# Attention with an adjacency mask: the eighth step's mask moved ahead of the turning, and the buffers of the bounced chunks arranged anew

## The edit

- In the last step of each tile (s % 8 == 7) VectorE masks, takes the chunk's maximum, the row maximum and its negative before it makes the residual of the turned chunk and flips the odd one. In the other steps the order stays.
- The parts of a bounced chunk are made 12 steps after its scores and no longer 13, so in odd steps; its product stays at 14. GpSimd makes the residual ahead of its addition to the diagonal.
- The parts of bounced chunks have two slots, so ScalarE waits for the product before the last. The raw tile that comes back from DRAM has one slot in place of two, so the transfer back of a chunk waits for the residual of the chunk before it.
- The residual rows (the layer's input, then its sum and output) have one slot in place of two. A tile's rows are loaded only after the tile before is stored; the store is issued ahead of the transfer back in the same turn, and the normalisation moves from the fourth step of a tile to the third.

```diff
@@ -728,7 +728,7 @@
     B = P // Q
     Z = 4
     BY_PE, BY_DMA = 0, 1
-    PE_AV, DMA_FLIP, DMA_PARTS, DMA_AV = 10, 8, 13, 14
+    PE_AV, DMA_FLIP, DMA_PARTS, DMA_AV = 10, 8, 12, 14
 
     with ExitStack() as ctx:
         def sb(name, shape, dt):
@@ -744,15 +744,15 @@
         pm = sb("pm", [P, NC + 1, CH], F32)
         bias = sb("bias", [P, 2, CH], BF16)
         turned = sb("turned", [P, 2, CH], F32R)
-        flip = sb("flip_parts", [P, 2, CH], F32R)
-        flip_raw = sb("flip_raw", [P, 2, CH], F32)
+        flip = sb("flip_parts", [P, 2, 2, CH], F32R)
+        flip_raw = sb("flip_raw", [P, CH], F32)
         q = sb("q", [P, FT, 2, 2 * P], F32R)
         strip = sb("strip", [P, (2 * NC - 1) * P], BF16)
         mx, sums = sb("mx", [P, 2, NC], F32), sb("sums", [P, 2, NC], F32)
         mrow, nmax = sb("mrow", [P, 2, 1], F32), sb("nmax", [P, 2, 1], F32)
         rsum, rinv = sb("rsum", [P, 2, 1], F32), sb("rinv", [P, 2, 1], F32)
         tick = sb("tick_att", [P, 1], F32)
-        rows = sb("rows_att", [P, 2, D], F32)
+        rows = sb("rows_att", [P, D], F32)
         stats, mv = sb("stats_att", [P, 2, 6], F32), sb("mv_att", [P, 2, 2], F32)
         veps, rstd = sb("veps_att", [P, 2, 1], F32), sb("rstd_att", [P, 2, 1], F32)
         scoreP = [ps(f"scoreP{i}") for i in range(4)]
...
@@ -838,8 +838,7 @@
                 if s8 < NC - EARLY:
                     sp.dma_start(adj[:, 8 + 2 * s8:10 + 2 * s8, :], x1T_dram[EARLY + s8, :, :]
                                  .rearrange("p (f n) -> p f n", f=FT)).then_inc(xt_in[s8], 16)
-            for n in range(2):
-                x1_load(n, n)
+            x1_load(0, 0)
             for s8 in range(4, 8):
                 if s8 - 4 < NC - EARLY:
                     sp.wait_ge(xt_lo, s8 - 3)
@@ -847,7 +846,7 @@
 
             def store(n, s):
                 sp.wait_ge(fin_ready, n + 1)
-                sp.dma_start(out[ds(n, 1), :, :].rearrange("o p n -> (o p) n"), rows[:, s, :])\
+                sp.dma_start(out[ds(n, 1), :, :].rearrange("o p n -> (o p) n"), rows[:, :])\
                     .then_inc(out_sent[s], 16)
 
             def bounce_out(k, j):
@@ -859,35 +858,37 @@
             def bounce_in(k, j, turnover):
 
                 i = PPB * k + j
-                if not is_static(k) or i >= 2:
-                    sp.wait_ge(flipped_lo, i - 1)
+                if not is_static(k) or i >= 1:
+                    sp.wait_ge(flipped_lo, i)
                 sp.wait_ge(z_out[j % Z], 16 * (PPB // Z * k + j // Z + 1))
                 for b in range(Q):
                     if turnover and b == Q - 1:
                         sp.wait_ge(out_sent[j // 4], 16 * k)
-                    sp.dma_start(flip_raw[b * B:(b + 1) * B, j % 2, :].rearrange("k (a e) -> k a e", a=Q),
+                    sp.dma_start(flip_raw[b * B:(b + 1) * B, :].rearrange("k (a e) -> k a e", a=Q),
                                  z_dram[j % Z, :, :].rearrange("(a k) (b e) -> b k a e", a=Q, b=Q)[b])\
-                        .then_inc(z_back[j % 2], 16)
+                        .then_inc(z_back, 16)
 
             def eight(k):
                 for j in range(PPB):
                     i = PPB * k + j
-                    turnover = j in (2, 6) and (not is_static(k) or k >= 1)
+                    turnover = j in (1, 5) and (not is_static(k) or k >= 1)
                     bounce_out(k, j)
                     if not is_static(k) or 1 <= i < PAIRS - PPB + 1:
                         sp.wait_ge(weighted, 2 * i)
                         adj_load(i + PPB - 1, (j - 1) % PPB)
+                    if turnover:
+                        store(2 * k - 2 + j // 4, j // 4)
                     bounce_in(k, j, turnover)
                     if turnover:
-                        x1_load(2 * k + j // 4, j // 4)
-                    if j in (1, 5) and (not is_static(k) or k >= 1):
-                        store(2 * k - 2 + j // 4, j // 4)
+                        x1_load(2 * k - 1 + j // 4, 1 - j // 4)
 
             eight(0)
             with sp.Fori(1, NT // 2 - 1) as k:
                 eight(k)
             eight(NT // 2 - 1)
             store(NT - 2, 0)
+            sp.wait_ge(out_sent[0], 16 * NT // 2)
+            x1_load(NT - 1, 1)
             store(NT - 1, 1)
             for s in range(2):
                 sp.wait_ge(out_sent[s], 16 * NT // 2)
@@ -913,14 +914,15 @@
                     pool.wait_ge(exp_done, t + 1)
                     nc.gpsimd.tensor_tensor(pm[:, slot(a), :], pm[:, slot(a), :], adj[:, a, :], ALU.mult)\
                         .then_inc(weighted, 1)
-                if live(k, s, -AHEAD):
-                    diag(k, s, AHEAD)
                 if not of_pe(s, DMA_PARTS) and live(k, s, DMA_PARTS):
                     i = nth(k, s, DMA_PARTS)
                     b = (s - DMA_PARTS) // 2 % 2
                     pool.wait_ge(flipped_hi, i + 1)
-                    nc.gpsimd.tensor_tensor(by_run(flip[:, LO, :]), raw_runs(b), by_run(flip[:, HI, :]).bitcast(F32),
+                    nc.gpsimd.tensor_tensor(by_run(flip[:, b, LO, :]), raw_runs(),
+                                            by_run(flip[:, b, HI, :]).bitcast(F32),
                                             ALU.subtract).then_inc(flipped_lo, 1)
+                if live(k, s, -AHEAD):
+                    diag(k, s, AHEAD)
                 if s % NC == 1 and of_tile(k, s, 3):
                     n, r = 2 * k + s // NC - 3, 1 - s // NC
                     pool.wait_ge(veps_ready, n + 1)
@@ -976,12 +978,11 @@
                     nc.scalar.activation(turned[:, HI, :], turnP[:, :], ACT.Copy).then_inc(turned_hi, 1)
                 if not of_pe(s, DMA_PARTS) and live(k, s, DMA_PARTS):
                     i = nth(k, s, DMA_PARTS)
-                    j = (s - DMA_PARTS) // 2 % PPB
-                    uses = (PPB // 2) * k + ((s - DMA_PARTS) // 2) // 2
-                    act.wait_ge(z_back[j % 2], 16 * Q * (uses + 1))
-                    if not is_static(k) or i >= 1:
-                        act.wait_ge(dma_av_done, i)
-                    nc.scalar.activation(by_run(flip[:, HI, :]), raw_runs(j % 2), ACT.Copy).then_inc(flipped_hi, 1)
+                    b = (s - DMA_PARTS) // 2 % 2
+                    act.wait_ge(z_back, 16 * Q * (i + 1))
+                    if not is_static(k) or i >= 2:
+                        act.wait_ge(dma_av_done, i - 1)
+                    nc.scalar.activation(by_run(flip[:, b, HI, :]), raw_runs(), ACT.Copy).then_inc(flipped_hi, 1)
 
             q_high(0, 0)
             q_high(0, 1)
@@ -1014,9 +1015,7 @@
                 nc.vector.tensor_scalar(bias[:, a % 2, :], adj[:, a, :], 0.0, -BIG, ALU.is_le, ALU.mult)\
                     .then_inc(bias_ready, 1)
 
-            def step(k, s):
-                if is_static(k) and k == 0 and s < NC - EARLY:
-                    xt_low(s)
+            def turning(k, s):
                 if of_pe(s, 9) and live(k, s, 9):
                     dve.wait_ge(turned_hi, nth(k, s, 9) + 1)
                     low(turned[:, LO, :], turnP[:, :], turned[:, HI, :].bitcast(F32)).then_inc(turned_lo, 1)
@@ -1026,6 +1025,12 @@
                     nc.vector.transpose(adj[:, a, :].rearrange("p (b g r) -> p g b r", b=Q, g=Q),
                                         pm[:, slot(a), :].rearrange("p (g b r) -> p g b r", b=Q, g=Q))\
                         .then_inc(flipped, 1)
+
+            def step(k, s):
+                if is_static(k) and k == 0 and s < NC - EARLY:
+                    xt_low(s)
+                if s % NC != NC - 1:
+                    turning(k, s)
                 if s % NC == 0 and of_tile(k, s, 2):
 
                     n, r = 2 * k + s // NC - 2, s // NC
@@ -1040,12 +1045,12 @@
                     dve.wait_ge(x1_in[r], 16 * k)
                     dve.wait_ge(pe_av_done, NC // 2 * (n + 1))
                     dve.wait_ge(dma_av_done, NC // 2 * (n + 1))
-                    nc.vector.scalar_tensor_tensor(out=rows[:, r, :], in0=accP[r][:, 0:D], scalar=rinv[:, r, :],
-                                                   in1=rows[:, r, :], op0=ALU.mult, op1=ALU.add)\
+                    nc.vector.scalar_tensor_tensor(out=rows[:, :], in0=accP[r][:, 0:D], scalar=rinv[:, r, :],
+                                                   in1=rows[:, :], op0=ALU.mult, op1=ALU.add)\
                         .then_inc(half_ready, 1)
                     dve.wait_ge(half_ready, n + 1)
-                    nc.vector.scalar_tensor_tensor(out=rows[:, r, :], in0=accP[r][:, D:2 * D], scalar=rinv[:, r, :],
-                                                   in1=rows[:, r, :], op0=ALU.mult, op1=ALU.add).then_inc(y_ready, 1)
+                    nc.vector.scalar_tensor_tensor(out=rows[:, :], in0=accP[r][:, D:2 * D], scalar=rinv[:, r, :],
+                                                   in1=rows[:, :], op0=ALU.mult, op1=ALU.add).then_inc(y_ready, 1)
                 if live(k, s, 0):
                     t, u, c = BODY * k + s, s // NC, s % NC
```

(18 more changed lines are left out.)

## What the kernel has to compute

```python
def gc_layer(x, adj, W):
    return jnp.concatenate([x, adj @ x], axis=1) @ W

def L0(x, adj, W1, W2):
    return relu(gc_layer(relu(gc_layer(x, adj, W1)), adj, W2))

def L1(x, S, W, U):
    S = S + jnp.eye(n)
    h = x @ W
    scores = jnp.where(S > 0, h @ U @ h.T, -jnp.inf)
    att = softmax(scores, axis=-1) * (S > 0)
    return (S * att) @ h

x = layernorm(x + L0(x, adj, W1, W2))
x = layernorm(x + L1(x, adj, W, U))
```

## Baseline

| what | value |
|---|---|
| time, median of 3 runs | 1702.02 us (1700.4 to 1702.59) |
| time of the profiled execution | 1701.33 us |
| its span in the trace | 1699.5 us |
| TensorE busy | 1647.4 us, 97% |
| TensorE weight loads | 1375.7 us, 81% |
| VectorE busy | 1091.8 us, 64% |
| ScalarE busy | 755.1 us, 44% |
| GpSimd busy | 654.2 us, 38% |
| granted TensorE clock, mean | 0.995 of full speed |

### Its profile

How to read it: one execution, slowest core, us unless ns; L and a number is a source line. 1 busy time by engine, 2 the same in 40 slices (tenths; PEclk the granted TensorE clock), 3 DMA queues, 4 the chain that set the end, 5 groups by cost and what they waited for, 6 DMA issues and landing times. The chain is left out here.

```text
span 1699.5 us, 28711 instructions
## 1 busy us (share of the span) xinstructions
PE 1647.4 (97%) x8272; PEld 1375.7 (81%) x8272; DVE 1091.8 (64%) x2484; ACT 755.1 (44%) x1462; POOL 654.2 (38%) x715
## 2 busy tenths in 40 slices
PE   8999999999999999999889999999999999999996
PEld 6888888888888888888768888888888888888875
DVE  5555445555565666656666777777776777776774
ACT  5555444445543444434424434434444444444443
POOL 0000000000000000000257777777787787787785
PEclk9999999999999999999999999999999999999998
DMA  7655555556555555556555555555555555555542
GB/s 285 216 201 193 185 189 187 178 194 217 192 191 188 203 204 200 188 192 204 179 182 167 166 186 169 170 179 168 174 181 163 179 172 171 181 170 172 180 154 91
DMA packets 173561, 312.80 MB, mean 184 GB/s; under 512 B 19280, under 2 KB 101200, under 8 KB 173520
## 3 DMA queue, kind: packets, MB, share of 16 engines
q1 hardware_dynamic: 166608, 299.70, 53.8%
q10 hardware_dynamic: 6912, 12.59, 2.0%
HBM read 261.88 MB, written 50.33 MB: 184 GB/s over the span
## 5 line engine op out<-in xcount | busy, mean ns | idle before, releaser
L423 DVE TENSOR_TENSOR adj_parts<-adj_raw,adj_parts 128x512 fp32r<-128x512 f32 x512 | 349.9, 691 | 305.1 <-ACT adj_parts L275 304.5
L275 ACT ACTIVATE adj_parts<-adj_raw 128x512 fp32r<-128x512 f32 x512 | 320.9, 631 | 390.0 <-PE aggP L561 380.5
L914 POOL TENSOR_TENSOR pm<-pm,adj 128x512 f32<-128x512 f32 x256 | 343.4, 1342 | 187.3 <-ACT pm L969 187.2
L252 POOL TENSOR_TENSOR rstd<-veps,neg_half 128x1 f32<-128x1 f32 x32 | 18.0, 563 | 803.1 <-DVE veps L506 803.1
L1059 DVE CUSTOM_DVE_ANT_0 pm<-scoreP,bias 128x512 f32<-128x512 f32 x256 | 176.2, 688 | 143.9 <-PE scoreP L1101 142.4
L976 ACT ACTIVATE turned<-turn_att 128x512 fp32r<-128x512 f32 x128 | 76.8, 600 | 344.4 <-PE turn_att L1143 344.4
L969 ACT ACTIVATE pm<-pm,nmax 128x512 f32<-128x512 f32 x256 | 182.6, 714 | 99.4 <-DVE nmax L1068 99.4
L1116 PE MATMUL accP<-node_x,flip_parts 128*128 128x512 f32 x512 | 198.5, 421 | 22.3 <-POOL flip_parts L922 22.2
L559 PE MATMUL aggP<-adj_parts,node_x 128*128 128x512 f32 x512 | 201.6, 394 | 7.8 <-DVE adj_parts L423 7.8
L1099 PE MATMUL scoreP<-node_h,q 128*128 128x512 f32 x512 | 202.6, 396 | 1.2 <-DVE q L994 1.2
L559 PE MATMUL aggP<-adj_parts,node_h 128*128 128x512 f32 x512 | 202.3, 395 | 0.0
(11 more groups left out here) (140 smaller groups left out, 2803.3 us busy)
## 6 DMA issues: line engine op xcount, KB each, us to landing
adj_raw<-adjT SPq DMA_DIRECT2D x256, 512.0 KB, 3.4
adj<-adjN SPq DMA_DIRECT2D x128, 512.0 KB, 3.5
zd<-adj SPq DMA_DIRECT2D x128, 256.0 KB, 2.1
flip_raw<-zd SPq DMA_DIRECT2D x512, 64.0 KB, 2.1
src_raw<-xT SPq DMA_DIRECT2D x8, 512.0 KB, 4.1
h1T<-outT ACTq DMA_DIRECT2D x8, 512.0 KB, 3.6
src_raw<-h1T SPq DMA_DIRECT2D x8, 512.0 KB, 5.2
rows<-x_rows SPq DMA_DIRECT2D x32, 128.0 KB, 3.9
```

What stands on the lines that cost most here:

```text
L275: return nc.scalar.activation(out, value, ACT.Copy)
L423: return nc.vector.tensor_tensor(out, value, high.bitcast(F32), ALU.subtract)
L914: nc.gpsimd.tensor_tensor(pm[:, slot(a), :], pm[:, slot(a), :], adj[:, a, :], ALU.mult)\
```

## A guess before measuring

TensorE, busy 98 of every 100 us in attention, was taken to set the time. 15.2 - 3 - 1 - 3 gave about 8 us less: 1694 us, between 1686 and 1705.

## On the chip

Run time went up by 3.3%.

The kernel after takes 1756.93 us in the median of 4 runs (1752.98 to 1760.17), against 1701.21 us of the kernel before: a ratio of 1.0326, 95% interval 1.0303 to 1.0349. It is 3.3% slower. The profiled execution took 1752.98 us.

A forecast was written before the change was run, and what follows sets the result against it.

The forecast's parts named there:

- 15.2 us of TensorE's waiting: TensorE's wait on GpSimd's residual of a bounced chunk, 16 pieces between 880 and 1650 us; all taken as gone.
- 3 us as given back: Turned chunk's residual ends about 1.0 us later, after TensorE reads it: 0.2 us in 16 tiles, 3 us lost.
- The named rival: GpSimd's in-order multiply (1.3 us) falls into the one-slot loop: 6.8 against 6.4 us, 128 pairs, about 1737 us; slower 0.14.
- the loop through the one raw slot: Bounce-in issue, landing, copy, residual: about 5.5 us a pair, said to fit TensorE's 6.4 us, but not the last tile.
- cost of 1 us: Normalisation put ahead of the fourth step's residual may cost 1 us in all.
- The 3 us put down for the last tile: One-slot loop doesn't fit the last tile's 3.8 to 4.8 us, where residuals already wait for the bounce: 3 us more.

## Afterwards

### Why the prediction was wrong

The forecast was about 8 us faster, 1694 us in a range up to 1705; the kernel after took 1756.9 us. The main cause is a step that the sum left out: the residual rows went from two slots to one, so a tile's rows can be loaded only after the rows of the tile before are stored, and that chain of transfers ended after VectorE needed it. VectorE waited 64.1 us for the rows and TensorE 41.4 us for VectorE. The one raw slot belongs to the cause: it holds SyncE's queue, and with two raw slots the same chain ended in time.

- **The missing term.** The forecast put no cost on giving up the second row slot. With two slots the load of a tile's rows was issued some 23 us before its use (at 1301.27 for 1324.54 us), and VectorE never waited for it. With one slot the load was issued 2.5 us before (median), and VectorE waited 64.1 us for it between 900 and 1650 us, in 25 pieces, and TensorE then waited 41.4 us for VectorE's residual of the turned chunk. With the load alone moved ahead of the transfer back in SyncE's order (SyncE waits there for the store to land), the time fell from 1756.9 to 1705.6 us. With two slots for the rows, and their load and store where they were in the kernel before, it fell to 1687.9 us; the rest was as in the kernel after, but for the diagonal, which that kernel doesn't always add at its place (the additions have the same size). So giving back the second row slot is worth 69 us and takes with it the whole loss.
- **One row slot alone is not enough.** The kernel before with one row slot took 1703.8 us, 0.12% over the time of before, and with the new order besides 1690.4 us. The one raw slot makes the transfer back wait for GpSimd's residual of the chunk before. SyncE works in program order, so what stands behind waits too: the transfer out (1.9 us after its flip), the store, the load. In the kernel after one such load was issued 4.8 us after the store, and the store 3.2 us after the flip; in the kernel before with one row slot it was 4.1 us and 1.1 us. No run took the one raw slot apart from the two slots of parts and their earlier step, which came with it; that it is the raw slot is read from the trace, where a transfer back starts at 1320.16 us, right as the residual of the chunk before ends (1320.14).
- **The slow store.** The forecast gave the store no time. It lands in 1.8 us (median) in the kernel before, where it is issued after the transfer back, and in 4.0 us in the kernel after, where it is issued 0.5 to 0.6 us behind a load of 512 KB. The Trainium skill (DMA: Bandwidth & Descriptors, Queues, rings and completion order) says that each DMA engine takes up the descriptors of one ring in their order; the landing times of 1.8 and 4.0 us agree, though no run moved the store alone. A slow store is not enough for a loss, though: in the kernel before with one row slot it landed in 3.5 us, and the rows were there in time. With the rows' load put ahead of the transfer back it landed in 3.7 us, but it was still issued 3.0 to 3.2 us after the flip, not 1.1 to 1.3 us, as SyncE was still held by the transfer back of the chunk before; VectorE still waited 41.1 us for the rows, and that cure stopped at 1705.6 us.
- **The order of VectorE, right by itself.** The forecast took 15.2 us of TensorE's waiting as gone and 3 us as given back, because the turned residual ends later. With the new order alone in the kernel before the time was 1686.6 us, 16 us less; the wait for GpSimd's residual was gone, without the earlier step for the parts, and TensorE waited 5.2 us for the turned residual. The part given back was a little undersized. The gain is nevertheless above the 12 us of these two terms: TensorE's waits after 1650 us fell from 9.8 to 7.2 us, and it was busy 2.6 us less.
- **The order, in the whole change.** Where the rows come late, the new order puts a second mask and the row maximum between them and the turned residual. With the old order in the kernel after the time was 1730.1 us, so here the same reordering that gains 16 us loses 27 us. It gathers the delay into one gap of TensorE of up to 2.7 us in a tile (3.3 us in the last tiles); with the old order the longest between 900 and 1650 us is 2.0 us. In the profiled executions the two kernels are 23.3 us apart: TensorE is idle 10.8 us longer with the new order and, with the clock low more often (mean 0.982 against 0.993), busy 12.5 us longer.
- **The clock.** The forecast didn't reckon with it. Behind the gap of 2.36 us the granted clock was 0.55 over 3.3 us, near the lower level of 1.2 GHz, and a matmul that takes 0.40 us took 0.63 us. The mean clock was 0.982, against 0.995 before, and TensorE was busy 15.2 us longer over the same matmuls. That is the part of the loss beside the 36.5 us by which TensorE was idle longer. The Trainium skill (TensorE: Matmul & The Clock Gate, What's actually happening) says that a gate passes half the clock's pulses unless the array has been busy; the trace agrees with its two levels.
- **The named rival.** The forecast named a way to be slower, 1737 us: that GpSimd's multiply falls into the loop through the one raw slot, so that the loop sets the pace. The size was near by luck, the mechanism wrong. With two row slots and the one raw slot GpSimd waits 149.3 us for the copies, yet the kernel takes 1687.9 us: the loop, about 5.5 us by the forecast's own sum, fits into the 6.3 us that a pair of chunks takes there (120 pairs in 750 us). In these runs the raw slot does harm only by what it holds back in SyncE's queue.
- **The smaller terms.** The normalisation, moved to the third step, takes 0.41 us (median), not 1.38 us; where it was looked at (1312.60 us), GpSimd is waiting for a copy when it starts, which may be why, but no run tests it. No cost of 1 us, as put down for it, shows in these runs. The 3 us put down for the last tile were not measured by themselves; the kernel with two row slots, where TensorE waits 10.7 us after 1650 us (6.7 us for GpSimd's residual, 4.0 us for its weighted chunk) against 9.8 us before, shows about 1 us of it.

### What to carry to other kernels

When a change turns two slots into one, write out for each such buffer the whole chain that then has to fit between its last use and its next one, with the queue that issues it and all that stands ahead in that queue; a small buffer used once per tile can cost more than the large one in the loop. Put what an engine needs at a fixed time ahead of transfers that wait for another engine. And test the parts of a change one at a time: here the reordering alone gained 0.9%, and of the buffers that were rearranged beside it none gained anything.

### What the runs showed of the hardware

- After idle gaps of TensorE of 2.68 us (at 1001.2) and 2.36 us (at 1328.8) in the kernel after, the matmuls that follow run at the lower clock (0.79 us for the first, 0.63 us for the next), and after a gap of 2.32 us at 1274.0 too (0.70 and 0.63 us). After a gap of 2.32 us at 1489.9 they took 0.50 and 0.40 us, as after gaps of 1.0 us, and the granted clock stayed at 1.00 over the next 4.1 us. And after a gap of only 1.94 us at 1543.1 the clock was 0.55 from 1544.2 to 1547.5. So in this kernel gaps of 1.9 to 2.4 us sometimes cost the clock and sometimes don't.

```profile
1274.00 0.70 PE L1123 MATMUL accP<-node_x,turned 128*128 128x512 f32 x1 [2.32 <-DVE turned L995]
...
1274.71 0.63 PE L1123 MATMUL accP<-node_x,turned 128*128 128x512 f32 x1
...
1489.94 0.50 PE L1123 MATMUL accP<-node_x,turned 128*128 128x512 f32 x1 [2.32 <-DVE turned L995]
...
1490.39 0.40 PE L1123 MATMUL accP<-node_x,turned 128*128 128x512 f32 x1
...
1543.09 0.50 PE L1123 MATMUL accP<-node_x,turned 128*128 128x512 f32 x1 [1.94 <-DVE turned L995]
...
1543.98 0.63 PE L1123 MATMUL accP<-node_x,turned 128*128 128x512 f32 x1
```

- A store of 128 KB landed in 1.8 us (median) in the kernels that issue it right behind four transfers of 64 KB, and in 3.5 to 4.0 us in those that issue it 0.5 to 0.6 us behind a load of 512 KB.
